# A recurrence whose scan result moves from a PSUM bank to a ring of eight slots in SBUF

**Trace summary.** How to read it: one execution, slowest core, us unless ns; L and a number is a source line. 1 busy time by engine, 2 the same in 40 slices (tenths; PEclk the granted TensorE clock), 3 DMA queues, 4 the chain that set the end, 5 groups by cost and what they waited for, 6 DMA issues and landing times.

```text
span 3801.9 us, 50142 instructions; the slowest of 8 cores (3769.4 to 3801.9 us)
## 1 busy us (share of the span) xinstructions
PE 2114.2 (56%) x10180; PEld 1196.6 (31%) x10180; DVE 2458.2 (65%) x12139; ACT 1921.8 (51%) x10497; POOL 71.8 (2%) x170
## 2 busy tenths in 40 slices
PE   3766444555555555555556665565666565665542
PEld 2444222333333332333223333333333333333310
DVE  5655665666666666666666666666666666666655
ACT  4666443555555455555555555555555455555543
POOL 0100000000000000000000000000000000000000
PEclk7676666776776677677667777877877778777765
DMA  5454223333333333333334444434444444334321
GB/s 179 154 177 151 75 73 97 104 112 109 108 109 116 103 110 103 105 98 110 99 103 128 127 122 126 143 122 136 131 125 136 142 122 141 123 115 127 116 64 55
DMA packets 275222, 446.39 MB, mean 117 GB/s; under 512 B 30940, under 2 KB 162012, under 8 KB 270824
## 3 DMA queue, kind: packets, MB, share of 16 engines
q1 hardware_dynamic: 273768, 441.09, 37.2%
q0 software_dynamic: 1152, 2.10, 0.4%
HBM read 386.45 MB, written 58.72 MB: 117 GB/s over the span
## 4 chain that ended last, share of the span: by engine, by line
DVE 52%; ACT 32%; issue 8%; DMA 4%; PE 4%; SPq 0%; POOL 0%; DVEq 0%; ACTq 0%; POOLq 0%
DVE pk L662 40%; ACT d L740 32%; DVE pk L677 8%; DMA s_d<-stage 3%; PE pk L884 1%; PE pk L881 1%; DVE xnm L507 1%; DVE xnq L472 1%; DMA wc_sb<-wct 1%; PE pk L823 0%; DVE pk L554 0%; PE pk L843 0%; DVE mvm L500 0%; DVE mvq L465 0%; ACT d L760 0%
## 5 line engine op out<-in xcount | busy, mean ns | idle before, releaser
L662 DVE TENSOR_TENSOR_SCAN pk<-atab,d 128x16 f32<-128x16 f32 x8191 | 1646.6, 201 | 1282.9 <-ACT d L740 1121.9
L740 ACT ACTIVATE d<-pk 128x8 f32<-128x8 f32 x8192 | 1464.9, 179 | 1773.8 <-DVE pk L662 1613.8
L898 PE MATMUL pk<-xfT,w1r 128*128 128x256 bf16 x4096 | 744.0, 343 | 1028.0 <-ACT h_odd L776 512.2
L898 PEld LDWEIGHTS pk<-xfT,w1r 128*128 128x128 bf16 x4096 | 459.1, 119 | 1355.1 <-issue 1221.6
L677 DVE TENSOR_SCALAR pk<-pk,al,b_sb 128x128 f32<-128x128 f32 x1024 | 407.6, 398 | 0.0
L869 PE MATMUL pk<-xsT,wb_sb 128*128 128x256 bf16 x1984 | 356.1, 342 | 0.0
L916 PE MATMUL pk<-w2r,h_odd 128*128 128x512 bf16 x1024 | 320.9, 454 | 18.9 <-DVE qb L587 11.9
L869 PEld LDWEIGHTS pk<-xsT,wb_sb 128*128 128x128 bf16 x1984 | 242.8, 122 | 81.1 <-issue 9.0
L866 PE MATMUL pk<-sel,bBt 128*128 128x256 bf16 x248 | 84.8, 342 | 191.1 <-ACT d L760 164.2
L760 ACT ACTIVATE d<-pk 128x128 f32<-128x128 f32 x496 | 188.2, 379 | 0.5 <-PE pk L869 0.5
L750 ACT ACTIVATE stage<-raw 128x128 bf16<-128x128 f32 x512 | 153.9, 302 | 55.5 <-DMA s_d<-stage 55.2
(11 more groups left out here) (84 smaller groups left out, 1445.7 us busy)
## 6 DMA issues: line engine op xcount, KB each, us to landing
w1r<-s_d SPq DMA_DIRECT2D x512, 256.0 KB, 3.2
w2r<-s_d SPq DMA_DIRECT2D x1024, 128.0 KB, 3.1
raw<-w SPq DMA_DIRECT2D x32, 1024.0 KB, 6.9
xq<-xp SPq DMA_DIRECT2D x32, 512.0 KB, 4.0
xw<-xm SPq DMA_DIRECT2D x32, 512.0 KB, 4.3
s_d<-stage SPq DMA_DIRECT2D x32, 512.0 KB, 7.5
q_d<-qb SPq DMA_DIRECT2D x64, 256.0 KB, 2.1
raw<-xm SPq DMA_DIRECT2D x32, 512.0 KB, 4.5
```

The costliest lines, as they stand in the source:

```text
L662: i = vector.tensor_tensor_scan(out=u_ps[t % 8], data0=(amtab if t == HALF else atab), data1=d1[:, 16 * sl:16 * sl + 16], initial=0.0, op0 ...
L740: i = scalar.activation(out=d1r[:, (t + 1) % RING, :, 0], in_=u_rd[t % 8], func=AF.Tanh)
L898: i = tensor.matmul(out=f1_ps[g % 2], lhsT=w1r[g % 3][:, 128 * dc:128 * (dc + 1)], rhs=xfT[i_ % 2][:, 256 * dc:256 * (dc + 1)], start=(dc ...
```

**Timings so far.**

| what | value |
|---|---|
| time, median of 3 runs | 3795.97 us (3788.73 to 3796.79) |
| the profiled execution: time, span | 3803.42 us, 3801.9 us |
| spans of the 8 cores | 3769.4 to 3801.9 us |
| VectorE busy | 2458.2 us (65%), of it the scans 1646.6 us |
| ScalarE busy | 1921.8 us (51%), of it the tanhs of the steps 1464.9 us |
| TensorE busy, matmuls | 2114.2 us (56%) |
| GpSimd busy | 71.8 us (2%) |
| the chain that ended last, by line | scan L662 40%, step tanh L740 32%, L677 8% |

**Task.**

```python
def _L0_attn_ref(x, A, W_B, b_B, W_C, b_C):
    Bx = jnp.einsum('bld,ed->ble', x, W_B) + b_B
    h0 = jnp.zeros((x.shape[0], x.shape[2]), dtype=x.dtype)
    def step(h, bx_t):
        h = jnp.tanh(A * h + bx_t)
        return (h, h)
    _, hs = jax.lax.scan(step, h0, jnp.swapaxes(Bx, 0, 1))
    y = jnp.einsum('lbd,ed->lbe', hs, W_C) + b_C
    return jnp.swapaxes(y, 0, 1)
...
xn = _layernorm(x, axis=-1)
s = _L0_attn_ref(xn, L0_attn_A, L0_attn_W_B, L0_attn_b_B, L0_attn_W_C, L0_attn_b_C)
g = _silu(_L0_ffn_ref(xn, L0_ffn_w1, L0_ffn_b1, L0_ffn_w2, L0_ffn_b2))
x = x + s * g
```

**Patch.** The eight slots `u_ps` become slices of a new SBUF tensor of 128 floats per partition. The names, the scan, the tanh, their waits and the number of slots stay as they are.

```diff
@@ -176,6 +176,7 @@
         am_sb = sb("am_sb", DC)
         atab = sb("atab", 16)
         amtab = sb("amtab", 16)
+        u_sb = sb("u_sb", 128)
         xq = [sb(f"xq{p}", D) for p in range(2)]
...
@@ -224,7 +225,7 @@
         pk = [E(nc.psum_tensor(f"pk{i}", [128, 512], F32)) for i in range(8)]
-        u_ps = [pk[0].ap()[:, 16 * p:16 * (p + 1)] for p in range(8)]
+        u_ps = [u_sb[:, 16 * p:16 * (p + 1)] for p in range(8)]
         u_rd = [u_ps[p].rearrange("p (c k) -> p c k", k=2)[:, :, 1] for p in range(8)]
```

**Estimate beforehand.** The prediction took the kernel as bound by one scan-tanh chain of 8192 steps: 31 less 5 less 1 or 2 is about 25 ns a step, 205 us, so 3796 + 205 = about 4000 us, range 3925 to 4040.

**After the run.** New time over old: 1.0475, so slower.

The kernel with the change takes 3975.22 us (median of 4 runs, 3971.59 to 3977.44), the one before 3796.27 (median of 4). The ratio is 1.0475, with a 95% interval of 1.0457 to 1.0493: it became slower, by 179 us. The profiled execution of after took 3971.59 us, that of before 3803.42. They are of the slowest core of each, number 0 before and number 6 after. Core 0 was 13 us or more behind the other seven in before, so this pair shows less than the medians do: the mean span of all eight cores rose from 3784.9 to 3964.9 us, by 180.

What follows compares the result with a forecast made beforehand.

Steps and rivals of the forecast that it cites:

- one chain of alternating scans and tanhs bounds the kernel: VectorE's scan and ScalarE's tanh wait for each other through 8192 steps of 0.447 us, 3662 of the 3796 us.
- the read makes the tanh 31 ns longer: ScalarE's tanh, reading SBUF in place of PSUM, should go from 179 to about 210 ns.
- the scan gains 5 ns by writing SBUF: VectorE's scan should shorten by some 5 ns, as 128x128 operations take 280 ns writing PSUM and 275 writing SBUF.
- the pause between the instructions gives back 1 or 2 ns: Between scan and tanh, up to 10 ns of pause may fall away with the place written; 1 or 2 counted.
- the gain of one step counts 8192 times: Each change to a link of the chain counts in all 8192 steps; about 25 ns a step makes 205 us.
- steps whose gap is already filled absorb a little: Steps where another instruction already fills the gap on either engine absorb a little; nothing was taken off the 205 us.
- the 25 ns forecast: Each step of the chain should lengthen by about 25 ns: 31 less 5 less 1 or 2.
- The rival, a scan that is 40 ns shorter because its record hides a slow write to PSUM,: SBUF takes 40 ns off VectorE's 200 ns scan, the step falls 10 ns, to about 3715 us; chance of faster 0.08.

**Why the prediction was right or wrong.**

The main cause, outright: ScalarE's tanh of 8 elements takes 31 ns longer when it reads its input from SBUF than from PSUM (179 ns before, 210 after), and it sits in the chain scan, tanh, scan that sets the time. With the read alone moved to SBUF, from data that nobody rewrites, the kernel took 4046.7 us against 3807.1 of before on the same chip, +240 us. With the scan's write alone moved it took 3735.4, -72 us. The change does both and cost 179 us. The mean spans of the eight cores rose by 180 us.

- **That one chain of alternating scans and tanhs bounds the kernel** held. The step rose from 0.4454 to 0.4673 us in the steady stretch, 22 ns, and the rows of the two instructions rose by 31 - 8 = 23 ns together. Two steps of the forecast's sum were mis-sized, the scan's gain and the number of steps; both follow below.
- **That the read makes the tanh 31 ns longer** held to the nanosecond: 210 ns in place of 179. It was read from two other ScalarE instructions, of different functions and 128 elements, 302 ns from SBUF and 271 from PSUM. That this serves for 8 elements means that the cost is one of the instruction and not of the element. Reading the 8 elements side by side in place of every second one left the tanh at 212 ns, against 212 strided on the same core. The agreement to the nanosecond is partly luck: in the kernel after the change the same pair has 294 and 258, a difference of 36.
- **That the scan gains 5 ns by writing SBUF** had the right sign and was too small. It gained 8, from 201 to 193 ns, and did so too with the write alone moved. The 5 came from two VectorE instructions of 128 elements, 280 ns with a write to PSUM and 275 with one to SBUF. In the kernel after the change the same two have 280 and 269, 11 ns apart, so this pair could not have given the scan's gain to 3 ns.
- **That the pause between the instructions gives back 1 or 2 ns** came out about right in size, but not for its reason. The forecast read a pause of 40 ns behind the scan and 30 behind the tanh, from starts with two decimals, and took the place written as a possible cause of the difference. Averaged over 400 us the pauses are 34 and 33 ns before and 33 and 33 after: there was no difference of 10 ns.
- **That the gain of one step counts 8192 times** was too many. The forecast said that steps whose gap is already filled absorb a little, and put that at nothing. In the first 400 us, where the weights are prepared, a step takes 0.55 us both before and after: ScalarE waits there for DMAs, and that waiting fell from 49.7 to 39.7 us on the average of the eight cores while the scans done by then fell only from 666.5 to 654.9. On the two profiled cores 7541 steps behind that stretch x 21.9 ns = 165 us, and 3 us for 6 steps fewer in it, give the 168 us between the spans. With the 25 ns forecast, 7541 steps give 189 us in place of 205, so the count put 16 us too many into the sum, less the 3. The 3 ns by which the forecast of a step was too high, nearly all of it the scan's, put in 7541 x 3 = 23 us, which is the larger of the two.
- **The rival, a scan that is 40 ns shorter because its record hides a slow write to PSUM,** did not come. With the write alone moved, the scan fell by 8 ns.

The prediction was 4000 us and the measurement 3975.2, inside the stated 3925 to 4040. The steps that missed are the scan's gain, 5 ns where 8 were measured, and the count of the steps, 8192 where about 7540 carry the full cost.

**What to carry to other kernels.**

Where two engines hand a small result back and forth, its place is part of the latency of the loop: here PSUM to SBUF cost ScalarE's reader 31 ns and gave VectorE's writer 8, and the reader decided. Look for rows of the same kernel in which the same engine reads the other memory, and multiply by the number of steps that the loop really bounds, counted in a stretch, not by the number in the program. Half of such a change can be measured alone by letting one side use a constant buffer of the same shape and keeping all waits.

**What the runs showed of the hardware that was not expected.**

Some rows of instructions that the change doesn't touch changed their length, with the place that the instruction ahead of them uses. Why is not shown. The gelu of 128x128 that follows a tanh on ScalarE took 271 ns before and 258 after; 260 with the tanh's read alone in SBUF, 273 with the write alone. VectorE's masking of 128x256 integers took 282 ns before and 271 after, 271 with the scan's write alone moved, and 281 with the tanh's read alone. Others stayed: of these two of after, the first, which writes PSUM, has the 280 ns that it had before, and the second, which writes SBUF, has 269 where it had 275.

```profile
L555 DVE SCALAR_TENSOR_TENSOR pk<-pk,raw 128x128 f32<-128x128 f32 x256 | 71.1, 280 | 8.2 <-PE pk L824 7.2 <-issue 0.4
...
L588 DVE SCALAR_TENSOR_TENSOR qb<-pk,zb 128x128 f32<-128x128 f32 x256 | 68.9, 269 | 0.7 <-issue 0.7
```

Two rows of after, of ScalarE:

```profile
2102.42 0.21 ACT L741 ACTIVATE d<-u_sb 128x8 f32<-128x8 f32 x1 [0.26 <-DVE u_sb L663]
2102.53 0.26 ACT L777 ACTIVATE h_odd<-pk 128x128 bf16<-128x128 f32 x1
```

and the same pair of before:

```profile
2100.98 0.18 ACT L740 ACTIVATE d<-pk 128x8 f32<-128x8 f32 x1 [0.27 <-DVE pk L662]
2101.05 0.27 ACT L776 ACTIVATE raw<-pk 128x128 bf16<-128x128 f32 x1
```

The gelu's row begins while the tanh's still runs, 0.11 us after the tanh's start in the first pair and 0.07 in the second. From the tanh's start to the gelu's end is 0.37 us after and 0.34 before. So the gelu's row is 13 ns shorter, yet it ends about 30 ns later behind its tanh. A row that overlaps the one ahead is not a price by itself; differences between two such rows are good to some 5 ns here and no better. The pairs that the forecast was built on show it: 302 and 271 on ScalarE became 294 and 258, and 280 and 275 on VectorE became 280 and 269.
